# A recommendation tower whose last 128 samples take another form of layer 1

## What was changed

Layer 1 of the last tile is split differently. The first 64 samples (the last but one block) now go through whole 128x128 weight tiles, in four parts placed between the other work. Each half of the last block (32 samples) takes its `pairs` as the stationary operand, 32 columns wide, while all 512 columns of the layer 1 weights stream; the eight chunks of the contraction go in turn to four groups of 32 output partitions, so that each group holds a partial sum of two chunks. VectorE copies that 128x512 result to SBUF, and a product with a `fold` matrix (four identities of 32x32 on top of each other) adds the four groups and puts the hidden units back on the partitions. Layer 2 of the last tile is one untiled pass over 128 samples, and the last block's samples lie in another order in the tile. Layer 3 of the tile before comes one step later, and VectorE takes 12 of the 16 regrouping copies of the last but one block, where it took 8.

```diff
-    EARLY = 3 * N_FIELDS // 4
-    LATE = N_FIELDS - EARLY
+    PART = FQ // 2
...
+        fold = sb("fold", [P, N_FIELDS])
...
-        ps_early_l1 = [ps_l1[:, 0, 0:QUAD * EARLY], ps_l1[:, 1, 0:QUAD * EARLY],
-                       ps_ids[:, 0:QUAD * EARLY], ps_ids[:, P:P + QUAD * EARLY]]
-        ps_last_l1 = [ps_flat[m // 2][:, P * (m % 2):P * (m % 2) + QUAD * LATE] for m in range(M1C)]
-        ps_last_l2 = [ps_flat[2][:, P * m:P * m + QUAD * LATE] for m in range(M2C)]
+        ps_first_l1 = [ps_l1[:, :, :].rearrange("p m b -> p (m b)")[:, BLOCK * m:BLOCK * (m + 1)] for m in range(M1C)]
+        ps_partial = [ps_wide[:, :], ps_flat[0]]
+        ps_g = ps_gram[(BLOCKS - 1) % 2][:, :, :].rearrange("p g k -> p (g k)")
+        ps_sum = [[ps_g[:, N_FIELDS * m:N_FIELDS * (m + 1)] for m in range(M1C)],
+                  [ps_flat[1 + m // 2][:, N_FIELDS * m:N_FIELDS * (m + 1)] for m in range(M1C)]]
+        partial = [stage[1][:, :, :, :].rearrange("p h s j -> p (h s j)")[:, H1 * half:H1 * (half + 1)] for half in range(2)]
...
-        def early(x):
-            return x.rearrange("p (j r) -> p j r", j=QUAD)[:, :, 0:EARLY]
-
-        def late(x):
-            return x.rearrange("p (j r) -> p j r", j=QUAD)[:, :, EARLY:N_FIELDS]
-
-        def by_quad(x):
-            return x.rearrange("p (j r) -> p j r", j=QUAD)
+        def first(x):
+            return x[:, 0:BLOCK]
+
+        def part(x, half):
+            return x[:, BLOCK + N_FIELDS * half:BLOCK + N_FIELDS * (half + 1)]
...
-            def tiled_layer1(out, samples, m0, m1):
+            def first_layer1(m0, m1):
+                if m0 == 0:
+                    pe.wait_ge(pairs_ready, BLOCKS - 1)
+                    pe.wait_ge(late_pairs_ready, 2)
+                    pe.wait_ge(dense_loaded[(TILES - 1) % 2], 16 * TILES // 2)
+                    pe.wait_ge(hidden1_ready, TILES - 1)
                 for m in range(m0, m1):
                     for c in range(KC):
-                        for j in range(QUAD):
-                            p0 = N_FIELDS * j
-                            last = pe.matmul(out[m][p0:p0 + N_FIELDS, :],
-                                             w1_sb[:, c, m * P + p0:m * P + p0 + N_FIELDS],
-                                             samples(pairs[(TILES - 1) % 2][:, c, :]),
-                                             start=(c == 0), stop=(c == KC - 1))
+                        last = pe.matmul(ps_first_l1[m], w1_sb[:, c, m * P:(m + 1) * P],
+                                         first(pairs[(TILES - 1) % 2][:, c, :]), start=(c == 0), stop=(c == KC - 1))
                 if m1 == M1C:
                     last.then_inc(l1_done, 1)
 
-            def tiled_layer2(out, samples):
+            def partial_layer1(half):
+                pe.wait_ge(half_pairs_ready, 2 * (half + 1))
+                for c in range(KC):
+                    j = c % QUAD
+                    last = pe.matmul(ps_partial[half][N_FIELDS * j:N_FIELDS * (j + 1), :],
+                                     part(pairs[(TILES - 1) % 2][:, c, :], half), w1_sb[:, c, :],
+                                     start=(c < QUAD), stop=(c >= KC - QUAD))
+                last.then_inc(partial_done, 1)
+
+            def sum_layer1(half):
+                pe.wait_ge(partial_ready, half + 1)
+                pe.wait_ge(fold_ready, 1)
+                for m in range(M1C):
+                    last = pe.matmul(ps_sum[half][m], partial[half][:, m * P:(m + 1) * P], fold[:, :],
+                                     start=True, stop=True)
+                last.then_inc(summed, 1)
+
+            def last_layer2():
+                pe.wait_ge(hidden1_ready, TILES)
+                pe.wait_ge(last_hidden1_ready, 3)
+                pe.wait_ge(score_ready, TILES - 1)
                 for m in range(M2C):
                     for c in range(M1C):
-                        for j in range(QUAD):
-                            p0 = N_FIELDS * j
-                            last = pe.matmul(out[m][p0:p0 + N_FIELDS, :],
-                                             w2_sb[:, c, m * P + p0:m * P + p0 + N_FIELDS],
-                                             samples(hidden1[:, c, :]), start=(c == 0), stop=(c == M1C - 1))
+                        last = pe.matmul(ps_late_l2[m], w2_sb[:, c, m * P:(m + 1) * P], hidden1[:, c, :],
+                                         start=(c == 0), stop=(c == M1C - 1))
                 last.then_inc(l2_done, 1)
...
-                            layer3(TILES - 2)
                             spin(1)
                         if u == 4:
                             half_gram(0)
+                            first_layer1(0, 1)
                         if u == 5:
-                            early_layer1(0, M1C // 2)
+                            layer3(TILES - 2)
+                            first_layer1(1, 2)
+            partial_layer1(0)
             half_gram(1)
-            early_layer1(M1C // 2, M1C)
-            last_layer1()
-            early_layer2()
+            first_layer1(2, 3)
+            sum_layer1(0)
+            partial_layer1(1)
+            first_layer1(3, M1C)
+            sum_layer1(1)
...
             def regroup_upper(f):
                 n, u = f // 2, f % 2
+                s0, per = (0, FQ) if f == BLOCKS - 2 else (FQ * u, TQ)
                 act.wait_ge(gram_done, f + 1)
                 act.wait_ge(l1_done, n - 1)
                 for q in range(QUAD):
                     c0 = 1 if q == 0 else 0
-                    for j in range(QUAD // 2, QUAD):
+                    for j in range(QUAD // 2 if f == BLOCKS - 3 else QUAD - 1, QUAD):
                         moved = act.copy(
-                            pairs[n % 2][N_FIELDS * q:N_FIELDS * (q + 1), c0:KC, TQ * j + FQ * u:TQ * j + FQ * (u + 1)]
+                            pairs[n % 2][N_FIELDS * q:N_FIELDS * (q + 1), c0:KC, per * j + s0:per * j + s0 + FQ]
                             .rearrange("p c g -> p g c"),
                             ps_gram[f % 2][N_FIELDS * j:N_FIELDS * (j + 1), :, KC * q + c0:KC * (q + 1)])
...
-                    if t > BPG and t % BPG != 0 and u == (2 if t == BLOCKS - 1 else 5):
+                    if t > BPG and t % BPG != 0 and u == (0 if t == BLOCKS - 1 else 5):
...
-            act.wait_ge(l1_done, TILES)
+            act.wait_ge(summed, 1)
             act.wait_ge(l2_done, TILES - 1)
             for m in range(M1C):
-                rectified = act.activation(early(hidden1[:, m, :]), by_quad(ps_early_l1[m]), ACT.Relu,
+                rectified = act.activation(part(hidden1[:, m, :], 0), ps_sum[0][m], ACT.Relu,
+                                           bias=b1_sb[:, m:m + 1])
+            rectified.then_inc(last_hidden1_ready, 1)
+            act.wait_ge(l1_done, TILES)
+            for m in range(M1C):
+                rectified = act.activation(first(hidden1[:, m, :]), ps_first_l1[m], ACT.Relu,
                                            bias=b1_sb[:, m:m + 1])
             rectified.then_inc(hidden1_ready, 1)
-            act.wait_ge(l1_done, TILES + 1)
+            act.wait_ge(summed, 2)
             for m in range(2):
-                rectified = act.activation(late(hidden1[:, m, :]), by_quad(ps_last_l1[m]), ACT.Relu,
+                rectified = act.activation(part(hidden1[:, m, :], 1), ps_sum[1][m], ACT.Relu,
                                            bias=b1_sb[:, m:m + 1])
             rectified.then_inc(last_hidden1_ready, 1)
...
             def regroup(f):
                 n, u = f // 2, f % 2
...
-                    for j in range(QUAD // 2 if f >= BLOCKS - 3 else QUAD):
+                    for j in range(QUAD if f < BLOCKS - 3 else QUAD // 2 if f == BLOCKS - 3 else QUAD - 1):
-                            pairs[n % 2][N_FIELDS * q:N_FIELDS * (q + 1), c0:KC, TQ * j + FQ * u:TQ * j + FQ * (u + 1)]
+                            pairs[n % 2][N_FIELDS * q:N_FIELDS * (q + 1), c0:KC, per * j + s0:per * j + s0 + FQ]
...
+            def take_partial(half):
+                dve.wait_ge(partial_done, half + 1)
+                dve.tensor_copy(partial[half], ps_partial[half]).then_inc(partial_ready, 1)
...
+            dve.wait_ge(identity_ready, 1)
+            dve.tensor_copy(fold[:, :], identity[:, 0:N_FIELDS]).then_inc(fold_step, 1)
+            for j in range(1, QUAD):
+                dve.wait_ge(fold_step, j)
+                folded = dve.tensor_tensor(fold[:, :], fold[:, :], identity[:, N_FIELDS * j:N_FIELDS * (j + 1)], ALU.add)
+                folded.then_inc(fold_ready if j == QUAD - 1 else fold_step, 1)
...
             relu2(TILES - 2)
+            regroup_half(0)
             take_score(TILES - 2)
-            regroup_half(0)
+            take_partial(0)
             regroup_half(1)
-            dve.wait_ge(l1_done, TILES + 1)
+            take_partial(1)
+            dve.wait_ge(summed, 2)
             for m in range(2, M1C):
```

(33 more changed lines are left out.)

## The computation

```python
e = jnp.stack([tbl_0[ids[:, 0]], ..., tbl_31[ids[:, 31]]], axis=1)   # 2048 samples x 32 fields x 256
iu, ju = jnp.triu_indices(32, k=1)
z = jnp.einsum('bnd,bmd->bnm', e, e)[:, iu, ju]                      # 496 dot products a sample
h = jnp.concatenate([z, dense_ctx], axis=1)                          # 496 + 16 = 512
h = jnp.maximum(h @ W_top1 + b_top1, 0.0)                            # 512 x 512
h = jnp.maximum(h @ W_top2 + b_top2, 0.0)                            # 512 x 256
y = h @ W_top3                                                       # 256 x 1
```

## Baseline

| what | value |
|---|---|
| median of 3 runs | 615.62 us (613.26 to 616.77) |
| the profiled execution's own time | 611.16 us |
| its span | 609.4 us |
| TensorE busy | 522.0 us (86%) |
| GpSimd busy | 432.3 us (71%) |
| VectorE busy, ScalarE busy | 275.0 us (45%), 218.9 us (36%) |
| start of the last indirect gather on GpSimd | 577.15 us |
| end of the last half's Gram products | 589.82 us |
| instructions | 25960 |

### One profiled run, no edit

How to read it: one execution, slowest core, us unless ns; L and a number is a source line. 1 busy time by engine, 2 the same in 40 slices (tenths; PEclk the granted TensorE clock), 3 DMA queues, 4 the chain that set the end, 5 groups by cost and what they waited for, 6 DMA issues and landing times.

```text
span 609.4 us, 25960 instructions
## 1 busy us (share of the span) xinstructions
PE 522.0 (86%) x11962; PEld 463.2 (76%) x11962; DVE 275.0 (45%) x596; ACT 218.9 (36%) x423; POOL 432.3 (71%) x463
## 2 busy tenths in 40 slices
PE   1349998999999998899889897988889798899875
PEld 0235795988888897879879796977879697887654
DVE  2003844737274645556354455546254555415231
ACT  1233334343333333334323334433323433343540
POOL 6776677777777777777777777777777777777700
PEclk9999999999999999999989999999999999999997
DMA  5587543443434343434334343433434333333300
GB/s 145 192 238 228 141 135 109 113 122 107 123 110 127 109 122 108 124 111 118 115 107 124 109 126 108 121 111 108 126 108 123 107 109 110 109 107 107 107 12 3
DMA packets 26415, 72.16 MB, mean 118 GB/s; under 512 B 8426, under 2 KB 9338, under 8 KB 25680
## 3 DMA queue, kind: packets, MB, share of 16 engines
q0 software_dynamic: 21888, 59.80, 35.6%
q1 hardware_dynamic: 4420, 10.72, 5.6%
HBM read 70.48 MB, written 0.01 MB: 116 GB/s over the span
## 4 chain that ended last, share of the span: by engine, by line
PE 65%; POOL 13%; DMA 10%; issue 9%; DVE 1%; ACT 1%; SPq 0%
PE ps_l L324 15%; PE ps_turn L240 15%; POOL rows L227 13%; PE ps_gram L291 12%; DMA rows<-in_table,index 10%; PE ps_pick L269 7%; PE ps_pick L271 7%; PE ps_l L338 2%; PE ps_l L255 1%; PE ps_pick L255 1%; PE ps_l L346 1%; DVE pairs L592 1%; PE ps_turn L355 0%; PE ps_wide L355 0%; PE ps_l L355 0%
## 5 line engine op out<-in xcount | busy, mean ns | idle before, releaser
L227 POOL DMA_INDIRECT rows<-in_table,index x456 | 431.5, 946 | 145.2 <-issue 120.9
L456 ACT COPY cols<-ps_turn 128x512 f32<-128x512 f32 x221 | 128.3, 590 | 320.2 <-PE ps_turn L240 319.9
L592 DVE COPY pairs<-ps_gram 32x112 f32<-32x112 f32 (+1 forms) x480 | 180.6, 376 | 134.5 <-PE ps_gram L291 128.4
L240 PE MATMUL ps_turn<-identity,rows 128*128 128x128 f32 x912 | 147.8, 290 | 51.1 <-DMA rows<-in_table,index 50.8
L240 PEld LDWEIGHTS ps_turn<-identity,rows 128*128 128x128 f32 x912 | 103.0, 145 | 69.7 <-DMA rows<-in_table,index 47.9
L291 PE MATMUL ps_gram<-cols 128*32 128x32 f32 x7936 | 108.9, 200 | 20.9 <-issue 19.4
L291 PEld LDWEIGHTS ps_gram<-cols 128*32 128x32 f32 x7936 | 90.1, 110 | 46.3 <-issue 41.4
L580 DVE TENSOR_TENSOR one_hot<-ps_wide,row_number 125x2048 fp32r<-125x2048 f32 x28 | 63.9, 2282 | 116.0 <-ACT ps_wide L473 115.9
L269 PE MATMUL ps_pick<-one_hot,table_hi 125*128 125x256 f32 x448 | 114.8, 294 | 0.4 <-ACT stage L477 0.4
L324 PE MATMUL ps_l<-pairs,w_sb 128*128 128x128 f32 x960 | 109.9, 275 | 0.6 <-DVE score L611 0.6
L271 PE MATMUL ps_pick<-one_hot,table_lo 125*128 125x256 f32 x448 | 110.0, 283 | 0.0
(11 more groups left out here) (63 smaller groups left out, 140.0 us busy)
## 6 DMA issues: line engine op xcount, KB each, us to landing
rows<-in_table,index POOLq DMA_INDIRECT x456
pick_id<-in_pick_ids SPq DMA_DIRECT2D x14, 250.0 KB
w_sb<-in_w_t SPq DMA_DIRECT2D x1, 2048.0 KB, 23.1
cols<-in_tbl SPq DMA_DIRECT2D x2, 1000.0 KB
stage<-in_tbl SPq DMA_DIRECT2D x2, 1000.0 KB
w_sb<-in_W_top SPq DMA_DIRECT2D x1, 512.0 KB, 26.8
pairs<-in_dense_t SPq DMA_DIRECT2D x16, 8.0 KB, 2.1
scores<-score SPq DMA_DIRECT2D x16, 0.5 KB
```

Source lines behind the costliest of these rows:

```text
L227: pool.indirect_dma_start(out=rows[x % ROWS][:, k, :], out_offset=None, in_=table, in_offset=bass.IndirectOffsetOnAxis(ap=index[:, t, i:i ...
L240: last = pe.transpose(ps_turn[x % TURNS][:, h, SPG * k:SPG * (k + 1), :], rows[x % ROWS][:, k, h * P:(h + 1) * P], identity[:, :])
L456: act.copy(cols[t % COLS][:, :, :, FPU * u:FPU * (u + 1)], ps_turn[x % TURNS][:, :, :, :]).then_inc(cols_ready, 1)
L592: last = dve.tensor_copy(pairs[n % 2][N_FIELDS * q:N_FIELDS * (q + 1), c0:KC, TQ * j + FQ * u:TQ * j + FQ * (u + 1)] .rearrange("p c g -> ...
```

## Measured

Change in run time: -1.1%.

| | before | after |
|---|---|---|
| median of 4 runs each | 614.44 us (613.18 to 616.77) | 607.55 us (604.39 to 608.15) |
| ratio of the two | | 0.9894, 95% interval 0.9853 to 0.9934 |
| the profiled execution's own time, its span | 611.16 us, 609.4 us | 607.6 us, 605.8 us |
| end of the last but one block's Gram products | 574.43 us | 578.97 us |
| end of the last half's Gram products | 589.82 us | 592.56 us |

The change made the kernel about 1.1% faster, 6.9 us by the medians. The two profiled executions differ by only 3.6 us, because the long part ahead of the tail, whose order of work is the same, ended 4.5 us later in the one after. That part ended anywhere from 574.4 to 579.0 us in the eight traces of this study, with and without the change. So the traces are compared by the tail alone.

The account below looks back on a forecast made before the run. TensorE's queue in the tail was taken as the bound. A path 7.4 us shorter and a start about 3 us sooner, against 1 to 3 us for the clock, gave 7 to 10, taken as 9 from 615.6: 606.5 us (601.5 to 611.5).

Parts of the forecast that it names:

- The main cause that the prediction named: TensorE in the last 18 us: four issue gaps, 6.95 us together, read as instructions arriving too slowly for short tiled products.
- 640 tiled records: Layers 1 and 2 behind the last half's Gram products: 640 tiled records counted there would become roughly 130.
- The order of the work: Start of the tail: half a Gram earlier on TensorE and layer 3's wait moved behind it, about 3 us sooner.
- The path behind the last Gram products: From the last Gram products to the score: steps summing to 10.6 us instead of 18.0, a gain of 7.4.
- the rest of the untiled layer 1 and the fold, 1.3 us: On the path after the partial product's copy and before relu: remaining untiled layer 1 plus the fold, 1.3 us.
- the regrouping: First step on the path after the last Gram products, ahead of the streamed partial product: 2.34 us.
- the copy: On the path after the streamed partial product: copying its result, 0.7 us.
- The clock: New products in the tail: TensorE waits more between short steps; a low clock through them would cost 1 to 3 us.
- The overlap of four column groups: Streamed partial products: eight take about 2 us if overlapped; otherwise about 9 us each, and the kernel ends near 620 us.
- The gain was put at 9 us: Whole kernel: terms sum to a gain of 7 to 10 us, taken as 9 from 615.6.

## Afterwards

### Why the prediction was right, and where its terms were off

The prediction was 606.5 us (601.5 to 611.5), the time 607.55. In what follows, the tail is the stretch from the end of the last but one block's Gram products to the last score copy, a gap is time in which TensorE stands still and the profile shows nothing that it waits for ("issue"), and short products are counted in the profile's records, two for each float32 product of the kernel.

The main cause that the prediction named holds: **before the change, TensorE stood still for instructions.** In the last 18 us it had four gaps of 1.97, 1.37, 2.19 and 1.42 us, 6.95 us together, among short products with 32 weight columns. After the change there are none there. Each run between two gaps is 128 products with their 128 weight loads; one 16 KB instruction packet moves 2.3 to 2.6 us ahead of each run's start; and from one such start to the next are 3.5 to 4.0 us, in all five kernels that kept layer 1 of the last 32 samples tiled. With three quarters of one run's arithmetic taken away and the instructions kept, its products took 1.28 us instead of 2.65, and the distance to the next run's start stayed at 4.02 us. With half of the sum for the last 32 samples left out, 128 products with a busy time of 1.3 us, the end of the kernel came 5.7 us sooner behind the last Gram products. With only the last 32 samples in the new form, the kernel took 608.37 us, ratio 0.9917 (0.9891 to 0.9944), and one of the four gaps was left. With only layer 2 untiled, 1.3 us were gained in the trace and the last gap was gone.

The prediction counted 640 tiled records in the last 18 us. That is the number of the whole tail; 128 of them, from 584.39 us on, stand ahead of the last Gram products, and 512 behind. After the change the same two layers have 128 records in the tail, as it said.

**The order of the work.** The forecast was a start about 3 us sooner for what follows the last Gram products, because layer 3 of the tile before no longer stands ahead of them. Measured: 1.8 us; with this reordering alone, 1.4 us, and all of it kept. It is a second, smaller cause. Two parts of untiled layer 1 and the first partial product, 2.0, 2.0 and 1.9 us, now stand in front, where one tiled run of 2.85 us stood. The regrouping copies also became quicker (eight of them 2.13 us instead of 2.34) in each kernel that has the new order of samples; the prediction didn't have this, and no run isolates it.

**The path behind the last Gram products** was put at 10.6 us and took 11.7. The mis-sized term is "the rest of the untiled layer 1 and the fold, 1.3 us". Two parts of untiled layer 1 take 2.0 us each and the two folds about 1 us each, 6 us in all, of which the sum had 1.3. A part has 16 records of 64 sample columns in 2.0 us, or 0.125 us each, while the same 16 records with 128 columns in layer 2 take 2.02: half the columns cost as much. What they share is the load of 128 weight columns (16 loads in 1.86 us), and with the weights cut into tiles of 32 columns the same part took 1.07 to 1.11 us. The Trainium skill, "TensorE: Matmul & The Clock Gate", section "LDWEIGHTS (loading the stationary operand)", puts a load at its number of columns divided by 1.2, in ns, which is about 107 for 128 columns; the trace has 116, so it agrees to within a tenth. That the path is only 1.1 us longer for it is because two other terms, counted in full at 2.34 and 0.7 us, cost nothing: the regrouping (2.15 us) and the copy (0.69 us) run beside this work. TensorE is busy for every microsecond from 580 to 600. So the path came out near its forecast partly by luck: one term was some 4.7 us too small, and two were 3 us too large.

**The clock.** The forecast was that the new tail would lose 1 to 3 us to waits at a low clock. The opposite happened: the granted clock is 1.00 through the whole new tail. It was the old tail that paid, at 0.50 (1.2 GHz) from 600 to 606 us, behind 6 us (595 to 601) in which TensorE was busy 2.65. Where the kernel before kept its full clock to the end, with half of that sum left out, 49 products took 1.26 us instead of 2.29. That kernel gained 5.7 us behind the last Gram products for one run less, whose distance is 3.5 us; the other 2 us go with the clock. So the clock is a second price, but it is not paid each time: this same kernel kept 1.00 behind 3 us (601 to 604) in which TensorE was busy 1.02. No run changes the clock alone.

**The overlap of four column groups**, the way in which the forecast could have failed, held: 8 streamed products of 512 columns, 16 records, take 1.92 us, where one of them alone takes 1.02 to 1.12. In a row they would have taken some 8 to 9 us, an estimate from these rows.

**The whole and the tail.** The gain was put at 9 us; the tail gained 8.1 in the traces, and the medians 6.9. So the forecast time is close by offsets too: the order gave 1.8 us instead of 3, the last stretch 6.3 instead of 7.4, and the 1 to 3 us taken off for the clock were not lost. The part ahead of the tail, the same in order, ended between 574.4 and 579.0 us in eight traces. In the trace after, 1.9 us of its delay were there at 67 us (the first rows were turned 0.8 us later, and a pair of products soon behind them took 1.71 us instead of 0.97), and from 500 to 560 us the granted clock was 0.97, where it was 1.00 before. That this is chance and not the few extra copies at the start was not tested by itself; kernels without them ended that part as late as 578.5 us.

### What to carry to other kernels

Count instructions and not only arithmetic where many short products stand together: here 128 product records with their loads did not pass in under 3.5 to 4.0 us, so tiled records of 10 to 22 ns each bought nothing once some 128 of them stood in a row. The sign is a gap ended by "issue" that comes after the same number of records each time, with one instruction packet ahead of its end; the cure is fewer, longer instructions, such as streaming the wide operand past a narrow stationary one, even if a copy and a fold are added. In a mix with long products the tiled form can still be the cheaper one: with the first 64 samples tiled again in the changed kernel, a part took 1.1 us against 2.0 and the stretch behind the last Gram products 10.3 us against 11.7, though a gap of 2.14 us ahead of it made the whole tail 1.95 us longer.

### What the runs showed that was not expected

Less work in a block changed nothing: the distance between two block starts was 4.02 us with 96 columns and with 24. The products of 128x128 weights cost 2.0 us per 16 records with 64 sample columns and with 128. Gaps on TensorE may cost twice: in six of the seven traces with such gaps in the tail the granted clock fell behind them, to 0.50 to 0.62 as a mean over 3 us; in the seventh it didn't.

The largest part of such gaps is still there. These rows sum up TensorE's idle time ahead of the Gram products of all blocks but the last (us in total, times, longest), before and after the change:

```profile
PE ps_gram L291 <- issue: 19.4, 22, 1.6
```

```profile
PE ps_gram L294 <- issue: 17.2, 22, 1.5
```

These too are short products with 32 weight columns. The change doesn't touch them, and what they cost was not tested: over the same execution TensorE also waits 50.8 us (before) for gathered rows, and a gap that only shortens such a wait costs nothing.
